# A graph layer with seven relations: all of Z in two parts, statistics behind X's maxima, and the power half a round late

**Profiler page.** The page is one execution under the profiler, slowest core; times in us unless marked ns, Lnnn a source line. Parts: engine busy times, 40 slices in busy tenths (PEclk is TensorE's granted clock), DMA queues, the critical chain, the costliest instruction groups (busy, mean ns, idle before and its releaser), DMA issues. The chain is left out here.

```text
span 220.8 us, 3947 instructions
## 1 busy us (share of the span) xinstructions
PE 207.1 (94%) x953; PEld 153.1 (69%) x953; DVE 190.2 (86%) x405; ACT 172.4 (78%) x464; POOL 176.9 (80%) x230
## 2 busy tenths in 40 slices
PE   7699979999999999999999999999999999999960
PEld 2377736777777777777777777777777777777740
DVE  2227679999999999999999899999999999999782
ACT  0667858878988898989989888989889888977511
POOL 3207859999898989899898979898998989896702
PEclk9999999999999999999999999999999999999996
DMA  5999999999899999979999989999999974101011
GB/s 160 264 266 260 280 296 207 252 281 243 209 190 211 243 206 264 212 224 149 230 210 220 254 182 252 177 244 190 240 199 223 220 132 95 50 0 48 4 48 48
DMA packets 60006, 42.39 MB, mean 192 GB/s; under 512 B 2704, under 2 KB 51728, under 8 KB 59984
## 3 DMA queue, kind: packets, MB, share of 16 engines
q1 hardware_dynamic: 42160, 32.35, 66.0%
q10 hardware_dynamic: 17696, 9.54, 23.4%
q0 software_dynamic: 128, 0.26, 0.5%
HBM read 37.94 MB, written 4.19 MB: 191 GB/s over the span
## 5 line engine op out<-in xcount | busy, mean ns | idle before, releaser
L637 POOL TENSOR_TENSOR a_lo<-a,a_hi 128x512 fp32r<-128x512 f32 x45 | 57.7, 1298 | 2.3 <-ACT a_hi L329 2.0
L337 ACT ACTIVATE at_hi<-at 128x512 fp32r<-128x512 f32 x60 | 37.3, 624 | 11.9 <-DVE at L463 11.8
L329 ACT ACTIVATE a_hi<-a 128x512 fp32r<-128x512 f32 x64 | 39.9, 624 | 3.5 <-DMA a<-in_adj_dram 2.0
L463 DVE STREAM_TRANSPOSE at<-blocks 128x512 f32<-128x512 f32 x60 | 39.3, 693 | 0.0
L643 POOL TENSOR_TENSOR at_lo<-at,at_hi 128x512 fp32r<-128x512 f32 x30 | 38.3, 1299 | 0.0
L503 DVE TENSOR_TENSOR best<-rel_ps,best 128x512 f32<-128x512 f32 x47 | 32.3, 687 | 3.5 <-PE rel_ps L779 0.3
L388 ACT ACTIVATE o<-t,shift,rstd 128x128 f32<-128x128 f32 x62 | 25.5, 482 | 5.4 <-POOL shift L742 5.4
L500 DVE SCALAR_TENSOR_TENSOR best<-rel_ps,c_col,best 128x512 f32<-128x512 f32 x32 | 24.0, 750 | 3.0 <-ACT best L382 1.0
L777 PE MATMUL y_ps<-at_hi,x_hi 128*128 128x512 f32 x62 | 25.7, 414 | 0.3 <-DVE at_lo L469 0.3
L779 PE MATMUL y_ps<-at_hi,x_lo 128*128 128x512 f32 x62 | 24.3, 393 | 0.0
L778 PE MATMUL y_ps<-at_lo,x_hi 128*128 128x512 f32 x62 | 24.3, 391 | 0.0
(11 more groups left out here) (126 smaller groups left out, 513.5 us busy)
## 6 DMA issues: line engine op xcount, KB each, us to landing
a<-in_adj_dram SPq DMA_DIRECT2D x29, 512.0 KB, 7.2
blocks<-in_adj_dram SPq DMA_DIRECT2D x30, 256.0 KB, 8.6
blocks<-in_adj_dram ACTq DMA_DIRECT2D x30, 256.0 KB, 9.9
xs<-in_x_dram SPq DMA_DIRECT2D x30, 128.0 KB, 9.5
out_dram<-o SPq DMA_DIRECT2D x30, 128.0 KB, 4.0
a<-in_adj_dram ACTq DMA_DIRECT2D x2, 256.0 KB, 6.0
a<-in_adj_dram SPq DMA_DIRECT2D x2, 256.0 KB, 8.1
a<-in_adj_dram ACTq DMA_DIRECT2D x1, 512.0 KB, 9.7
```

The lines of the kernel that those rows point to most:

```text
L329: act.activation(a_hi[g % 2][:, j, :], a[g % 3][:, j, :], ACT.Copy, accum_out=sums[g % 2][:, j:j + 1]).then_inc(a_hi_done[j], 1)
L337: act.activation(at_hi[g % 2][:, k, :], at[g % 2][:, k, :], ACT.Copy, accum_out=sums[g % 2][:, C + k:C + k + 1]).then_inc(at_hi_done, 1)
L463: dve.transpose(at[g % 2][:, k, :], blocks[g % 3][:].rearrange("p i (h k e) -> p k i h e", k=C, e=2)[:, k]).then_inc(at_tr, 1)
L637: pool.tensor_tensor(a_lo[g % 2][:, SPLIT_Z.index(j), :], a[g % 3][:, j, :], a_hi[g % 2][:, j, :].bitcast(F32), ALU.subtract).then_inc(a_l ...
```

**Timings so far.**

| what | value |
| --- | --- |
| time, median of 3 runs | 223.05 us (221.64 to 223.05) |
| time of the profiled execution | 222.56 us, its span 220.8 us |
| busy, share of the span | PE 94%, DVE 86%, ACT 78%, POOL 80% |
| granted TensorE clock, mean | 0.99 |
| window 84.00 to 97.50 us, busy of 13.50 us | PE 13.50, DVE 13.03, ACT 11.88, POOL 12.49 |
| one round, from VectorE's aggregation at 83.86 us to the next at 96.06 us | 12.20 us |

**Task.**

```python
# x: (16, 512, 128) f32, adj: (16, 512, 512) f32, W: (7, 144, 128), W_edges: (7, 16), b: (512, 128)
shifted = jnp.roll(eye, 1, axis=0)
A = [adj, adj, shifted, adj.T, adj.T, shifted.T, eye]              # 7 relations of each graph
HW = einsum('bnf,rfo->rbno', x, W[:, :128]) + (W_edges @ W[:, 128:])[:, None, None, :]
out = max over r of (A[r] @ HW[r]) + b
return layernorm(x + out, axis=-1)                                 # no scale, no shift, eps 1e-5
```

**Modification.** Z's chunk 0, before one whole float32 product, is split like the others (GpSimd forms its remainder). The rounding of the sums goes from GpSimd to ScalarE, their remainders to VectorE, and so do `var_eps` and `neg_mean` to ScalarE. GpSimd's power (`rstd`) and the normalisation of a graph come one round later; for this `t` is a ring of three and is normalised in place. On VectorE the statistics go from ahead of `split_xt` and X's maxima to behind them. ScalarE's order is changed, the first graph's four chunks are each loaded in two halves, one on each queue, and the waits of the loads for Z's products are dropped where the splits now cover them.

```diff
-WHOLE_Z, SPLIT_Z = (0,), (1, 2, 3)
+SPLIT_Z = (1, 2, 3, 0)
...
+        t = ring("t", 3, [P, C, OUT])
...
-            for j in (0, 2):
-                sp.dma_start(a[0][:, j, :], adj0_d[j]).then_inc(a0_in[j], 16)
+            for j in range(C):
+                sp.dma_start(a[0][0:64, j, :], adj0_d[j][0:64]).then_inc(a0_in[j], 16)
...
-                if g > 0:
-                    store(g - 1)
+                if g > 1:
+                    store(g - 2)
+            store(GRAPHS - 2)
...
+            def round_sums(g):
+
+                n = 2 * C
+                for s in a_hi_done:
+                    act.wait_ge(s, g + 1)
+                act.wait_ge(at_hi_done if g else at0_hi_done, C * max(g, 1))
+                act.wait_ge(pads_done, 5)
+                after(act, sums_tr, g - 1)
+                after(act, parts_done, g - 1)
+                parts = sum_parts[g % 2][:].bitcast(F32R).rearrange("p (b a n) -> p b a n", a=2, n=n)
+                act.activation(parts[:, :, 0, :], sums[g % 2][:].rearrange("p (a n) -> p a n", a=1).to_broadcast([P, 8, n]),
+                               ACT.Copy).then_inc(sums_hi_done, 1)
+
+            def constants(g):
+                act.wait_ge(mean_done, C * (g + 1))
+                after(act, rstd_done, g)
+                act.activation(var_eps[:], mean_var[:, :, 1], ACT.Identity, bias=eps[:, 0:1]).then_inc(var_done, 1)
+                after(act, shift_done, g)
+                act.activation(neg_mean[:], mean_var[:, :, 0], ACT.Copy, scale=-1.0).then_inc(neg_mean_done, 1)
...
                 split_z(g)
+                round_sums(g)
                 if more:
                     split_xt(g + 1)
+                    round_x(g + 1)
                     if g == 1:
                         split_a(g + 1, 1)
-                    split_a(g + 1, 2)
-                    round_x(g + 1)
                 spread_sums(g, (0, 1))
                 start_max(g)
                 spread_sums(g, (2, 3))
                 if g + 2 < GRAPHS:
                     load_blocks(g + 2)
+                if g > 1:
+                    normalize(g - 2, (0, 1))
+                if more:
+                    split_a(g + 1, 2)
+                split_y(g)
+                if g > 1:
+                    normalize(g - 2, (2, 3))
                 if more:
                     split_a(g + 1, 3)
-                split_y(g)
-                if more:
+                    split_a(g + 1, 0)
                     for k in AHEAD:
                         split_at(g + 1, k)
-                    split_a(g + 1, 0)
-                normalize(g - 1)
+                constants(g - 1)
                 if g + 2 < GRAPHS:
                     split_a(g + 2, 1)
+            normalize(GRAPHS - 2)
...
+            def split_sums(g):
+                n = 2 * C
+                dve.wait_ge(sums_hi_done, g + 1)
+                after(dve, sums_tr, g - 1)
+                remainders = sum_parts[g % 2][:].rearrange("p (r b a n) -> p r b a n", r=4, b=2, a=2)[:, :, 0, 1, :]
+                dve.tensor_tensor(remainders,
+                                   sums[g % 2][:].rearrange("p (a n) -> p a n", a=1).to_broadcast([P, 4, n]),
+                                   sum_parts[g % 2][:, 0:n].rearrange("p (a n) -> p a n", a=1).to_broadcast([P, 4, n]),
+                                   ALU.subtract).then_inc(parts_done, 1)
...
                 split_z(g)
+                split_sums(g)
                 add_residual(g - 1)
-                statistics(g - 1)
-                mean_and_variance(g - 1)
                 if g + 1 < GRAPHS:
                     split_xt(g + 1)
                 take_max(g, 1)
                 take_max(g, 2)
+                statistics(g - 1)
+                mean_and_variance(g - 1)
...
-                pool.wait_ge(mean_done, C * (g + 1))
-                after(pool, rstd_done, g)
-                pool.tensor_tensor(var_eps[:], mean_var[:, :, 1], eps[:], ALU.add).then_inc(var_done, 1)
-                after(pool, shift_done, g)
-                pool.tensor_tensor(neg_mean[:], zeros[:, 0:C], mean_var[:, :, 0], ALU.subtract
-                                   ).then_inc(neg_mean_done, 1)
                 after(pool, o_done, C * g)
                 pool.wait_ge(var_done, g + 1)
...
             for g in range(1, GRAPHS):
-                if 1 < g < GRAPHS - 1:
-                    split_a(g + 1, 1)
-                split_sums(g)
+
+                if g > 1:
+                    scale_and_shift(g - 2)
                 for k in SPLIT_Y_GPSIMD:
                     split_at(g, k)
-                if g == 1:
-                    split_a(g + 1, 1)
                 if g + 1 < GRAPHS:
                     split_x(g + 1)
-                scale_and_shift(g - 1)
-                if g + 1 < GRAPHS:
+                    split_a(g + 1, 1)
                     split_a(g + 1, 2)
+                    add_bias(g + 1)
                     split_a(g + 1, 3)
-                    add_bias(g + 1)
+                    split_a(g + 1, 0)
+            scale_and_shift(GRAPHS - 2)
...
                 for n, j in enumerate(SPLIT_Z):
                     pe.wait_ge(a_lo_done, len(SPLIT_Z) * (g - 1) + n + 1)
-                    product(z_ps[:], x_parts(g, j), (a_hi[g % 2][:, j, :], a_lo[g % 2][:, n, :]), n == 0, False)
-                for j in WHOLE_Z:
-                    op = pe.matmul(z_ps[:], xs[g % 3][:, j, :], a[g % 3][:, j, :], start=False, stop=j == WHOLE_Z[-1])
+                    op = product(z_ps[:], x_parts(g, j), (a_hi[g % 2][:, j, :], a_lo[g % 2][:, n, :]), n == 0,
+                                 j == SPLIT_Z[-1])
                 op.then_inc(z_mm, 1)
...
-            for chunks in ((0, 1), (2, 3)):
-                for j in chunks:
-                    pe.wait_ge(a0_in[j], 16)
-                    op = pe.matmul(z_ps[:], xs[0][:, j, :], a[0][:, j, :], start=j == 0, stop=j == C - 1)
-                if C - 1 in chunks:
+            for j in range(C):
+                pe.wait_ge(a0_in[j], 32)
+                op = pe.matmul(z_ps[:], xs[0][:, j, :], a[0][:, j, :], start=j == 0, stop=j == C - 1)
+                if j == C - 1:
                     op.then_inc(z_mm, 1)
                 for k in range(C):
-                    for j in chunks:
-                        op = pe.transpose(rel_ps[k][:, j * P:(j + 1) * P],
-                                          a[0][:, j, k * P:(k + 1) * P], ident)
-                    if C - 1 in chunks:
+                    op = pe.transpose(rel_ps[k][:, j * P:(j + 1) * P], a[0][:, j, k * P:(k + 1) * P], ident)
+                    if j == C - 1:
                         op.then_inc(at0_tr, 1)
```

More of the change, by code:

```diff
@@ L111, in graph_layer @@
         sum_parts = ring("sum_parts", 2, [P, P])
-        o = ring("o", 2, [P, C, OUT])
-        sums_hi = sb("sums_hi", [P, 2 * C], F32R)
+        t = ring("t", 3, [P, C, OUT])
         sum_rows = sb("sum_rows", [P, NODES], F32R)
@@ L121, in graph_layer @@
         best_by_chunk = sb("best_by_chunk", [P, NODES])
-        t = sb("t", [P, C, OUT])
         stats = sb("stats", [P, C, 6])
@@ L142, in graph_layer @@
         x_in = [sem(f"x_in{n}") for n in range(3)]
-        stored = [sem("stored0"), sem("stored1")]
+        stored = [sem(f"stored{n}") for n in range(3)]
         stored_last = sem("stored_last")
@@ L257, in load_a @@
                 after(sp, a_lo_done, len(SPLIT_Z) * (g - 3))
-                after(sp, z_mm, g - 2)
                 if g == 3:
+                    sp.wait_ge(z_mm, 1)
                     sp.wait_ge(at0_tr, C)
@@ L272, in load_x @@
                 after(sp, xb_done, g - 2)
-                after(sp, z_mm, g - 2)
+                if g == 3:
+                    sp.wait_ge(z_mm, 1)
                 if g in (3, 4):
@@ L282, in store @@
                     if g == 0:
-                        sp.dma_start(out0_d[e * 64:(e + 1) * 64], o[0][e * 64:(e + 1) * 64]).then_inc(stored[0], 16)
+                        sp.dma_start(out0_d[e * 64:(e + 1) * 64], t[0][e * 64:(e + 1) * 64]).then_inc(stored[0], 16)
                     else:
-                        sp.dma_start(out_d[g][e], o[g % 2][e:P:2]).then_inc(stored[g % 2], 16)
+                        sp.dma_start(out_d[g][e], t[g % 3][e:P:2]).then_inc(stored[g % 3], 16)
             sp.dma_start(xs[0][0:64], x0_d[0:64]).then_inc(x_in[0], 16)
-            for j in (0, 2):
-                sp.dma_start(a[0][:, j, :], adj0_d[j]).then_inc(a0_in[j], 16)
+            for j in range(C):
+                sp.dma_start(a[0][0:64, j, :], adj0_d[j][0:64]).then_inc(a0_in[j], 16)
             sp.dma_start(w[0:64], w_d[0:64]).then_inc(w_in, 16)
@@ L304, in _ @@
                     load_x(g + 3)
-                if g > 0:
-                    store(g - 1)
+                if g > 1:
+                    store(g - 2)
+            store(GRAPHS - 2)
             for n, j in enumerate(LAST_ON_VECTOR):
                 sp.wait_ge(o_last_done, n + 1)
```

(38 more changed lines are left out.)

**Outcome.** The kernel now needs 11.9% more time.

The changed kernel takes 248.42 us (247.81 to 249.68, 4 runs) against 222.81 us before (221.64 to 223.05, 4 runs): a ratio of 1.119, 95% interval 1.112 to 1.126. It is slower by 25.6 us. The profiled execution has a span of 245.9 us, and TensorE's granted clock is 0.99 as before.

The account below looks back on a forecast made before the run. TensorE and VectorE, both full and handing work to each other in a ring, were taken to bound it: 1.25 - 0.39 - 0.17 = 0.7 us a round, about 13 rounds, +9 us; forecast 231.5 us, 227 to 235 in 8 of 10 cases.

Parts of the forecast that it names:

- the ring: TensorE and VectorE wait on each other each round; statistics behind X's maxima delay yt_lo, round grows 0.7 us, +9 us.
- Z and the start: Z's chunk 0 as three partial products on TensorE saves 0.17 us a round; halved first chunks may save 0.5 us.
- The rest lies off this ring: Work moved among GpSimd, ScalarE and VectorE, later store and normalisation: no cost priced; engines get more room in longer rounds.

**Why the prediction had the direction and missed the size.**

**The main cause.** Putting the statistics behind the X maxima costs twice. One cost was forecast: VectorE and TensorE wait for each other in a ring, and the ring gets longer. The other was not: VectorE's and GpSimd's at_lo, the remainders of the adjacency's transpose, now run side by side, and VectorE's are held up. With the statistics alone put back ahead the kernel took 225.86 us instead of 248.42, so 22.6 of the 25.6 us hang on this one part. What is left is a second collision, of the subtraction of the sums that the change gave to VectorE, less what the rest of the change gains. The runs split the loss into steps, each against its neighbour (the kernel before ran at medians of 222.3 to 222.9 us beside them):

| kernel | us | step |
| --- | --- | --- |
| before | 222.8 | |
| changed, statistics ahead, the subtraction of the sums replaced by an operation on PSUM (remainders left out) | 220.3 | -2.5: Z in two parts, start, other orders |
| the same, statistics behind, GpSimd's at_lo held back | 231.1 | +10.7: the ring |
| the same, the subtraction on two SBUF operands again | 236.6 | +5.5: subtraction blocked by GpSimd |
| changed kernel (GpSimd not held back) | 248.4 | +11.8: at_lo blocked by GpSimd |

The second step also holds GpSimd's wait; with statistics ahead and the subtraction blocked that wait cost 2.1 us, so the ring itself is worth about 8.7 to 10.7 us. The blocked subtraction costs 5.5 us in either order: with the statistics ahead and GpSimd free, replacing it took the kernel from 225.86 to 220.34 us.

**The ring: right.** The prediction said that behind the X maxima the statistics leave a hole ahead of them and delay yt_lo, the remainder of Y for which TensorE waits, and that this adds 0.7 us a round, 9 us in all. In the changed kernel VectorE stands idle for 0.67 us ahead of the X maxima, and TensorE waits 0.68 us for yt_lo in each settled round (9.5 us over 14 rounds). With both collisions taken out (GpSimd's at_lo held back, the sums' remainders left out) the kernel took 231.08 us, a round of 12.95 us against 12.20 before. That is the whole of what the prediction had priced, and close to its 231.5 us.

**Z and the start: the right way, and small.** Three partial products take 0.69 us where the whole one held TensorE for 0.86, the 0.17 us a round that were priced. The Z products of graph 1 begin 1.07 us earlier, where 0.5 was said for the start; no run takes this part by itself. With the statistics ahead and the subtraction of the sums freed, the rest of the change gained 2.5 us on the kernel before (ratio 0.989, interval 0.985 to 0.993). That kernel leaves the remainders out, so the 2.5 us also hold the time of that work.

**"The rest lies off this ring": the step that failed.** The prediction put at nothing whatever GpSimd and VectorE's new operation would do: GpSimd was to get more room in a longer round, and the subtraction of the sums was to be small. The runs showed 11.8 and 5.5 us in their place. Both terms failed in the same way: here VectorE's operations with two operands in SBUF stood still while GpSimd worked in SBUF, and TensorE waited for two of them, at_lo (6.5 us in all) and the subtraction of the sums (4.8 us).

- In the trace of the changed kernel VectorE's second at_lo begins at 86.31 us, 0.25 us after GpSimd's first has begun (86.06 us). It takes 1.78 us instead of 0.68 (the pair is 2.35 us long), and GpSimd's two take 1.48 and 1.74 us instead of 1.30. The subtraction of the sums, 88.61 to 89.28 us, ends when GpSimd's pair does, 86.06 + 3.18 = 89.24 us. In between, zt_lo, which has an operand in PSUM, takes its usual 0.68 us beside the same GpSimd operation.
- With GpSimd's at_lo held back behind VectorE's, no at_lo of VectorE's took over 0.69 us, and the kernel went from 248.42 to 236.60 us. With the subtraction of the sums turned into an operation on PSUM it took 0.18 us instead of 0.67 to 0.70, and the kernel went from 236.60 to 231.08 us.
- One settled round of the changed kernel missed the collision: GpSimd began its at_lo at 129.56 us, behind VectorE's pair (128.29 us, 1.25 us long). That round took 13.23 us where the others took about 14.2.
- The new operation differs from the subtraction in kind, too, so its 0.18 us alone does not show why the subtraction is long. Its ends do: in the changed kernel all 16 subtractions end 0.04 to 0.05 us behind the end of a GpSimd operation, and so do all 64 in the four other runs that have it. None ran free of GpSimd, so its own length is not known.

The Trainium skill, page SBUF — State Buffer, section "SBUF: two separate sides", states this as a rule: VectorE and GpSimd share a port pair under an exclusive lock, a VectorE operation with two SBUF inputs needs it against a GpSimd operation that reads SBUF, and the loser blocks fully. The trace agrees, by the 0.68 us that became 1.78.

**Why the collision was smaller before.** A small one was there. In the trace of before, VectorE and GpSimd:

```profile
91.48 1.29 POOL L637 TENSOR_TENSOR a_lo<-a,a_hi 128x512 fp32r<-128x512 f32 x1
...
92.37 1.55 DVE L469 TENSOR_TENSOR at_lo<-at,at_hi 128x512 fp32r<-128x512 f32 x2
...
94.45 2.56 POOL L643 TENSOR_TENSOR at_lo<-at,at_hi 128x512 fp32r<-128x512 f32 x2
```

VectorE's first at_lo runs into the end of GpSimd's a_lo and takes 0.94 us instead of 0.65, in 10 of the 14 rounds by the same 0.3 us. The 1.55 us of this pair could have been read before the change as a sign that the two engines hold each other up. GpSimd's at_lo came later, behind VectorE's pair (92.37 to 93.92 us), because GpSimd rounded and split the sums ahead of it, and for that it waited for ScalarE's last at_hi, the rounded parts of the adjacency's transpose. The change took the sums from GpSimd, and with them that distance.

This alone did not hold VectorE up in the settled rounds. With the statistics ahead GpSimd's at_lo usually begins 0.10 us behind VectorE's second one, and GpSimd is held; in the changed kernel it begins 0.25 us ahead of it, and VectorE is held. A third of a microsecond decides which engine waits. A round that is longer by 0.3 us does not reverse this: with TensorE's first X relation computed twice the kernel took 230.89 us and VectorE's pair stayed at 1.26 us. That GpSimd comes early in the changed kernel because ScalarE's a_hi, its input, is let go ahead of the delay and VectorE's transposes behind it, is read from the order of the timeline; no run tests it alone.

**What to carry to other kernels.**

When work is moved on one engine's list, follow both what it delays and what it now leaves running beside it: the engine that gains slack arrives early and can stand in another's way. An operation that seems only to cost time, as GpSimd's work on the sums did, may also be keeping two engines apart, so before it is removed, look at which operations will then overlap, and whether VectorE's have both operands in SBUF. A slot in which an engine would wait anyway is the free place for its side work; moving the work out of it costs its length less the slack of the next wait. Here 1.25 us of statistics made the round 0.86 us longer (12.09 to 12.95 us, without the two collisions and with GpSimd held back in the second).

**What the runs showed of the hardware beyond that.**

- A short operation is held as well: the subtraction of 32 columns lasted until the GpSimd operation beside it ended, 0.67 us at the median (up to 0.93) in the changed kernel and 0.48 us with the statistics ahead, against 0.18 us for an operation of 32 columns that reads PSUM. Work for VectorE that is "small" has to be priced by what GpSimd is doing.
- The blocking goes both ways. With the statistics put back, GpSimd's first at_lo began 0.10 us behind VectorE's second and took 1.74 us instead of 1.30, while VectorE's took 0.68.
- Not every GpSimd operation holds VectorE up for as long as it runs. With the statistics put back, in one round, GpSimd's rstd (93.81 to 94.83 us) ran beside the first at_lo of VectorE (from 94.38 us) and neither was longer than usual, 1.02 us and a pair of 1.25 us; the next GpSimd operation, shift, took 0.72 us instead of 0.20 and ended at 95.69 us, just behind VectorE's second at_lo (95.63 us). The Trainium skill's page SBUF — State Buffer, same section, says that the pair is held for the whole instruction; for rstd, which works long on four columns, this trace does not show it. Nor does the one with the subtraction freed, where an at_lo of VectorE (175.97 to 176.62 us) ran inside an rstd (175.72 to 176.72 us) at its usual 0.65 us. GpSimd's spans in a profile are rough, though.
